# A graph network and a slice attention: the graph layers reordered, their products in three fp32r passes, and a column of ones

**Trace summary.** One profiled execution on the slowest core, in us unless ns is written; L12 is line 12 of the kernel. 1 busy time (PEld: TensorE's weight loads), 2 busy tenths in 40 slices (PEclk: granted clock), 3 DMA queues, 4 the chain that ended last, 5 costly groups with the idle time before them and its releaser, 6 DMA issues. The chain is left out here.

```text
span 5660.4 us, 153854 instructions
## 1 busy us (share of the span) xinstructions
PE 4941.6 (87%) x30148; PEld 3923.9 (69%) x30148; DVE 4554.1 (80%) x13641; ACT 3036.3 (54%) x10957; POOL 3182.6 (56%) x5235
## 2 busy tenths in 40 slices
PE   5999977760069998999989999999999999799999
PEld 2444432220058887888878888888888888599999
DVE  5999986659966665666679999999999999577777
ACT  3777753330034444444458887778777777333333
POOL 3666658874466665666657776667666766200000
PEclk9999989995589999999999999999999999799999
DMA  0000002219966665767744444444444444288888
GB/s 26 0 0 0 0 18 59 60 45 326 332 207 204 202 204 175 206 203 203 204 152 155 154 154 139 142 138 152 138 138 138 144 139 138 85 285 287 285 286 270
DMA packets 787874, 875.93 MB, mean 155 GB/s; under 512 B 102664, under 2 KB 655649, under 8 KB 787828
## 3 DMA queue, kind: packets, MB, share of 16 engines
q1 hardware_dynamic: 679908, 747.01, 41.6%
q0 software_dynamic: 56304, 77.18, 5.5%
q10 hardware_dynamic: 51616, 51.26, 2.6%
HBM read 592.86 MB, written 358.90 MB: 168 GB/s over the span
## 5 line engine op out<-in xcount | busy, mean ns | idle before, releaser
L1248 POOL DMA_INDIRECT others<-features,row x1173 | 1213.4, 1034 | 775.9 <-POOL row L1238 483.7
L1486 ACT ACTIVATE ex<-lg,nmx 128x64 f32<-128x64 f32 x3128 | 1039.2, 336 | 1.4 <-DVE nmx L1412 1.4
L1278 PE MATMUL ps_sum<-ident,scaled_own 128*128 128x128 f32 x2346 | 656.9, 280 | 378.7 <-DVE scaled_own L1163 361.6
L1282 PE MATMUL ps_sum<-pick,others 128*128 128x128 f32 x4692 | 857.0, 278 | 10.7 <-DMA others<-features,row 10.7
L1356 DVE SCALAR_TENSOR_TENSOR z<-ps_out,dinv,gb_sb 128x256 f32<-128x256 f32 x1173 | 564.6, 481 | 369.9 <-PE ps_out L1297 360.0
L1297 PE MATMUL ps_out<-gw_sb,sumT_all 128*128 128x256 f32 x3128 | 806.3, 380 | 0.0
L1282 PEld LDWEIGHTS ps_sum<-pick,others 128*128 128x128 f32 x4692 | 722.4, 194 | 35.6 <-DMA others<-features,row 11.6
L1469 ACT ACTIVATE y<-z,cinv 128x256 f32<-128x256 f32 x782 | 397.3, 508 | 649.3 <-DVE z L1356 643.1
L1322 PE MATMUL ps_tok<-xn,w 128*128 128x256 f32 x3128 | 739.3, 379 | 1.5 <-DVE w L1426 1.5
L1278 PEld LDWEIGHTS ps_sum<-ident,scaled_own 128*128 128x128 f32 x2346 | 333.0, 142 | 510.6 <-DVE scaled_own L1163 449.2
L1322 PEld LDWEIGHTS ps_tok<-xn,w 128*128 128x128 f32 x3128 | 591.4, 190 | 95.9 <-DVE w L1426 2.3
(11 more groups left out here) (266 smaller groups left out, 12709.5 us busy)
## 6 DMA issues: line engine op xcount, KB each, us to landing
own<-features SPq DMA_DIRECT2D x1173, 128.0 KB
features<-y SPq DMA_DIRECT2D x782, 128.0 KB
slice_weights<-w SPq DMA_DIRECT2D x391, 256.0 KB, 2.1
o_w<-slice_weights SPq DMA_DIRECT2D x195, 512.0 KB
x_rows<-y SPq DMA_DIRECT2D x391, 128.0 KB
xres<-in_x SPq DMA_DIRECT2D x390, 128.0 KB
o_x<-x_rows SPq DMA_DIRECT2D x195, 256.0 KB
out<-o_o SPq DMA_DIRECT2D x195, 256.0 KB
```

Source lines behind the costliest of these rows:

```text
L1248: nc.gpsimd.indirect_dma_start(out=others[b][:], out_offset=None, in_=source[0:NT * P, :], in_offset=bass.IndirectOffsetOnAxis(ap=row[:, r ...
L1278: nc.tensor.matmul(ps_sum[b][:, part], scaled_own[:, q, part], ident[:], is_transpose=True, start=True, stop=False)
L1282: last = nc.tensor.matmul(ps_sum[b][:, part], others[o][:, part], pick[:, q, :], start=False, stop=True)
L1486: nc.scalar.activation(ex[:, b, part], lg[:, b, part], ACT.Exp, bias=nmx[:, b, h:h + 1], accum_out=tot[:, b, h:h + 1]).then_inc(exp_done, 1)
```

**Starting point.**

| | us |
|---|---|
| time, median of 3 | 5693.95 (5690.72 to 5697.7) |
| profiled execution, its own time | 5662.2 |
| its span | 5660.4 |
| TensorE matmul busy | 4941.6 (87%) |
| VectorE busy | 4554.1 (80%) |
| ScalarE busy | 3036.3 (54%) |
| GpSimd busy | 3182.6 (56%) |
| granted TensorE clock, mean | 0.957 |

**Task.**

```python
def _gcn_conv(x, W, b, row, col, val, n):
    h = x @ W
    msg = val[:, None] * h[col]
    out = jax.ops.segment_sum(msg, row, num_segments=n)
    return out + b
...
    for W, b in ((W0, b0), (W1, b1), (W2, b2)):
        val = _gcn_norm(row, col, n)      # dinv[row] * cinv[col], from degrees
        x = jax.nn.relu(_gcn_conv(x, W, b, row, col, val, n))
...
    slice_weights = softmax((x_mid @ W_slice + b_slice) / temp, axis=-1)
    slice_norm = slice_weights.sum(axis=2)
    slice_token = einsum('bhnc,bhng->bhgc', fx_mid, slice_weights) / (slice_norm[..., None] + 1e-05)
    # attention among the 64 slice tokens of each head, then
    out_x = einsum('bhgc,bhng->bhnc', out_slice, slice_weights)
    return out_x.transpose(0, 2, 1, 3).reshape(B, N, INNER) @ W_out + b_out
...
x = x + gnn(layernorm(x));  x = x + ffn(layernorm(x))
```

**Change tried.**

- The layer-norm pass also multiplies by the first layer's weights (fp32) and scales by `cinv`; so each table in DRAM holds rows already multiplied.
- Graph layers 0 and 1 aggregate those rows, with `dinv` in the picking matrix (`slot_dinv`) and in `own_scale`, apply bias and ReLU on ScalarE on the transposed sums, split them into high and low parts, and multiply by the next layer's weights in three fp32r passes.
- The last layer has no product of its own: it aggregates untransposed, adds the node's own row on VectorE, and takes both biases (of the layer and of the logits) by a matmul of high and low parts.
- A column of ones behind `xn` gives the sum of the slice weights in the token matmul, which GpSimd summed before. The normalisation moves from VectorE to ScalarE.
- The weight stage and the degree stage make the parts and keep `slot_dinv`.

```diff
-        gw_last = [sb(f"gw_last_{part}", [P, FC, D], FP32R) for part in ("high", "low")]
+        gw_parts = [sb(f"gw_{part}", [P, LAYERS - 1, FC, D], FP32R) for part in ("high", "low")]
...
+                    def keep_values(g):
+                        dve.wait_ge(value_made, g.n + 1)
+                        k = tiles(g)
+                        V.tensor_copy(slot_dinv[:, bass.ds(g.n * G, k)],
+                                      slot_value[:, g.slot(2), 0:k]).then_inc(value_kept, 1)
...
-        layer_norm_pass(nc, x, tables[0], NT, LAST, D, minus_half, eps, cinv, sb, sem)
+        project_first(nc, x, tables[0], dict(NT=NT, LAST=LAST, D=D, FC=FC, minus_half=minus_half, ident=ident,
+                                             w=gw_sb[:, 0, :, :], cinv=cinv), sb, ps, sem)
...
+            # project_first, TensorE and ScalarE
+                def turn(t, p):
+                    for j in range(in_pair(t, p)):
+                        for f in range(FC):
+                            last = nc.tensor.transpose(ps_T[p][:, j, part], xn[:, t.slot(B), 2 * p + j, part],
+                                                       k["ident"][:])
+                def project(t, p):
+                    for j in range(in_pair(t, p)):
+                        for f in range(FC):
+                            last = nc.tensor.matmul(ps_out[p][:, j, :], xnT[:, p, j, f * P:(f + 1) * P],
+                                                    k["w"][:, f, :], start=(f == 0), stop=(f == FC - 1))
+                def copy_turned(t, p):
+                    nc.scalar.activation(xnT[:, p, 0:m, :], ps_T[p][:, 0:m, :], ACT.Copy).then_inc(turned_copied, 1)
+                def scale_out(t, p):
+                    for j in range(in_pair(t, p)):
+                        last = nc.scalar.activation(y[:, b, 2 * p + j, :], ps_out[p][:, j, :], ACT.Copy,
+                                                    scale=cinv[:, bass.ds(n, 1)])
...
+            # graph_layer
+                def project(t):
+                    for f in range(FC):
+                        last = split_product(nc, ps_out[b], [part[:, q, f * P:(f + 1) * P] for part in hT_parts],
+                                             [part[:, f, :] for part in k["w_parts"]], f == 0, f == FC - 1)
+                for t in steps(pe, -2, NT, G, end=NT, ahead=2, buffers=G):
+                    at(t, 2, aggregate)
+                    at(t, 0, project)
+                for t in steps(dve, -3, NT, B, end=NT, ahead=3):
+                    at(t, 3, pick_others)   # (iota == slot_node) * slot_dinv, 128 wide
+                    at(t, 1, low_part)      # hT - high, 256 wide
+                    at(t, 3, scale_own)     # own * own_scale, 256 wide
+                    at(t, 0, scale_out)     # ps_out * cinv, 256 wide
+                for t in steps(act, 0, NT, B):
+                    relu(t)                 # two of 128 wide, bias by partition
+                    high_part(t)            # copy to fp32r, 256 wide
...
+            # last_layer
+                def aggregate(t):
+                    nc.tensor.matmul(ps_sum[b], k["bias_pick"][:], k["gb_parts"][:], start=True, stop=False)
+                    nc.tensor.matmul(ps_sum[b], pick[:, q, :], others[o][:], start=False, stop=True).then_inc(sums, 1)
+                def logits(t):
+                    nc.tensor.matmul(ps_log[b], k["bias_pick"][:], k["blog_parts"][:], start=True, stop=False)
+                    for f in range(FC):
+                        last = split_product(nc, ps_log[b], [part[:, b, f * P:(f + 1) * P] for part in xnT],
+                                             [part[:, f, :] for part in k["wlog"]], False, f == FC - 1)
+                def tokens(t):
+                    for i in range(IC):
+                        last = nc.tensor.matmul(ps_tok[i], w[0:n, q, i * P:(i + 1) * P], xn[0:n, t.slot(X), :],
+                                                start=first, stop=final, skip_group_check=True)   # xn is D + 1 wide
+                for t in steps(pe, -4, NT + 2, G, end=NT, behind=2, ahead=4, buffers=G):
+                    at(t, 1, turn)
+                    at(t, 4, aggregate)
+                    at(t, -2, tokens)
+                    at(t, 1, logits)
-                def add_weights(t):
-                    nc.gpsimd.tensor_tensor(ws[0:n, :], ws[0:n, :], w[0:n, t.slot(B), :], ALU.add).then_inc(wsum_done, 1)
+                def add_own(t):
+                    V.scalar_tensor_tensor(z[:, b, :], own[:, q, :], k["own_scale"][:, bass.ds(t.n, 1)], ps_sum[b],
+                                           ALU.mult, ALU.add).then_inc(z_done, 1)
+                def normalise(t):   # ScalarE
+                    nc.scalar.activation(xn[:, t.slot(X), 0:D], y[:, t.slot(B), :], ACT.Identity, bias=shift[:, b, :],
+                                         scale=rstd[:, b, :]).then_inc(xn_done, 1)
```

More of the change, by code:

```diff
@@ L237, in gnn_ffn @@
         slot_lane = sb("slot_lane", [P, NT])
+        slot_dinv = sb("slot_dinv", [P, NT])
+        own_scale = sb("own_scale", [P, NT])
+        over = sb("over", [P, 1])
         src_i = sb("src_i", [P, KE], I32)
@@ L244, in gnn_ffn @@
         token_sum = sb("token_sum", [P, IC, D])
-        weight_sum = sb("weight_sum", [P, INNER])
+        norm = sb("norm", [P, IC])
         with Phase(nc) as c:
@@ L280, in _ @@
                         sp.dma_start(to, frm).then_inc(loaded, 16)
-                    with nc.allow_non_contiguous_dma("one small vector, once"):
+                    with nc.allow_non_contiguous_dma("small vectors, once"):
+                        for l in range(LAYERS):
+                            sp.dma_start(gbT[:, l, :], gb[l].rearrange("(f p) -> p f", p=P)).then_inc(loaded, 16)
                         sp.dma_start(bx_sb[:], b_x.rearrange("(h c) -> c h", c=C)).then_inc(loaded, 16)
@@ L812, in _ @@
                     dve.wait_ge(masked, 2)
+                    ch.link(V.tensor_tensor(own_scale[:], selfs[:], dinv[:], ALU.mult))
+                    ch.link(V.tensor_tensor(scratch[:], dinv[:], slot_dinv[:], ALU.subtract))
+                    ch.link(V.scalar_tensor_tensor(slot_dinv[:], scratch[:], over[:], slot_dinv[:], ALU.mult, ALU.add))
                 @block.sync
@@ L877, in layer_norm_pass @@
         eps_t = sb("ln_eps", [P, T], c=c)
+        ps_T = [ps(f"ln_psT{i}", [P, 2, D], c) for i in range(PAIRS)]
+        ps_out = [ps(f"ln_ps_out{i}", [P, 2, D], c) for i in range(PAIRS)]
         cleared = sem("ln_cleared", c)
@@ L891, in tiles, with in_pair @@
             return T if t.g is not None or t.at < NG - 1 else NT - (NG - 1) * T
+        def in_pair(t, p):
+            return min(2, tiles(t) - 2 * p)
         with nc.Block() as block:
@@ L905, in _ @@
                             sp.dma_start(xin[0:n, b, j, :], x[r0:r0 + n, :]).then_inc(x_in[b], 16)
+                for t in steps(sp, 0, NG, B):
+                    load(t)
             @block.gpsimd
@@ L912, in _ @@
                 for t in steps(pool, 0, NG, B):
-                    b, k = t.slot(B), tiles(t)
+                    b, m = t.slot(B), tiles(t)
                     pool.wait_ge(var_done, t.n + 1)
[L915 to L920, removed]
+                    s = scale[:, b, 0:m]
+                    nc.gpsimd.tensor_tensor(s, mv[:, b, 0:m, 1], eps_t[:, 0:m], ALU.add).then_inc(eps_added, 1)
+                    pool.wait_ge(eps_added, t.n + 1)
+                    nc.gpsimd.tensor_tensor(s, s, k["minus_half"][:, 0:m], ALU.pow).then_inc(scale_done, 1)
             @block.vector
@@ L959, in _ @@
                     else:
-                        r0, k = t.at * T * P, tiles(t)
-                        act.dma_start(to[r0:r0 + k * P, :].rearrange("(j p) n -> p j n", p=P),
-                                      y[:, b, 0:k, :]).then_inc(y_out[b], 16)
+                        r0, m = t.at * T * P, tiles(t)
+                        act.dma_start(to[r0:r0 + m * P, :].rearrange("(j p) n -> p j n", p=P),
+                                      y[:, b, 0:m, :]).then_inc(y_out[b], 16)
+                for t in steps(act, -1, NG + 1, B, end=NG, behind=1, ahead=1):
+                    for p in range(PAIRS):
+                        if p == 1:
+                            at(t, -1, store)
+                        at(t, 1, lambda u: copy_turned(u, p))
+                        at(t, 0, lambda u: scale_out(u, p))
                 for b in range(B):
@@ L1079, in _, with row_setter, set_out_rows, graph_layer @@
                         nc.tensor.matmul(ps_comb[:], same[:], feat[:], start=True, stop=True).then_inc(combined, 1)
[L1082 to L1089, removed]
+AHEAD, ROWS, RING = 8, 4, 16
+def row_setter(nc, pool, row, slot_row, row_made, NT, passed):
+    def set_out_rows(t):
+        r, n = t.slot(RING), min(ROWS, NT - t.at) if t.g is None else ROWS
+        nc.gpsimd.tensor_copy(row[:, r:r + n], slot_row[:, bass.ds(t.n, n)]).then_inc(row_made, 1)
```

(148 more changed lines are left out.)

465 lines of the change are left out of this document (213 added, 252 removed).

**Forecast.** TensorE was taken to bound the changed stages, transfers the layer-norm pass before the change. 5694 + 125 - 90 - 275 + 15 = 5469 us, range 5370 to 5575, faster by over 0.2% at 0.94.

**Effect.** Change in run time: -4.1%.

| | before | after |
|---|---|---|
| time, median of 4, us | 5692.34 (5663.83 to 5697.7) | 5456.03 (5452.45 to 5457.76) |
| profiled execution, its own time, us | 5662.2 | 5454.82 |
| its span, us | 5660.4 | 5453.1 |

The ratio is 0.9594, with a 95% interval of 0.9562 to 0.9626: 236 us less. The change is faster, near the 5469 us that were predicted. Stages are cut at an instruction that both programs have at the start of each (a clearing of a buffer on GpSimd, or, for the slice tokens, VectorE's first step on the sums of the slice weights).

What follows compares the result with a forecast made beforehand.

Steps and rivals of the forecast that it cites:

- The layer-norm pass, forecast at +125 us: Layer-norm pass with the first graph layer's product: TensorE needs 426 us, 445 with fill and gaps, against 320 before: +125.
- The strongest way to slower: Layer-norm pass: TensorE stays at granted clock 0.51, 426 becomes about 850 us, kernel near 5980 us; slower given 0.04.
- Graph layers 0 and 1, forecast at -90 us: Graph layers 0 and 1: six fp32r passes replace four fp32 ones, could give back 118 us; taken as -90.
- The last layer, forecast at -275 us: Last graph layer: without its product and with a cheaper aggregate, a tile takes 4.35 us for 5.05: -275 us.
- TensorE's work from 4.80 to 4.19 us a tile: Last layer: product -0.72 us, aggregate 0.68 to 0.56, logits +0.23, so TensorE's busy time falls from 4.80 to 4.19 us.
- Gaps of 0.16 us a tile: Last layer: TensorE's 4.19 us busy time a tile was taken as 4.35 us with gaps.
- No other engine takes over: Last layer: VectorE loses three wide instructions, GpSimd the weights' sum, ScalarE stays near 3.8 us a tile; none takes over.
- Small parts: +15 us forecast: The weights' parts, the small loads and the kept degree values add about 15 us.
- The spreading back was to stay: Last stage, from 4880 us on: its time stays unchanged.

**Why the prediction was right in the total and wrong in two of its terms.**

The kernel went from 5692.34 to 5456.03 us. The main cause is TensorE's path in the last graph layer: the layer took 346 us less, 5.03 to 4.15 us for each of 391 tiles, because its product by the weights left it and because TensorE's gaps closed. Against this, 127 us were paid in the layer-norm pass, which took over the first layer's product.

The forecast of 5469 us was 13 us off, and that nearness was luck: it counted 90 us of gain in graph layers 0 and 1 that did not come, and missed 71 us of gain in the last layer.

**The layer-norm pass, forecast at +125 us: right, +126.7.** The forecast was that TensorE, idle there before, would need 1.09 us a tile for two transposes and a product of four fp32 records (the forecast calls them passes), and so bound a pass that transfers had bound. Measured, a tile takes 1.10 us, TensorE is busy for 427 of 430 us there, and the stage went from 321.1 to 447.8 us; the DMA share fell from 0.97 to 0.74. The time of the product was taken from the old graph layers' timeline, 0.87 us, at a high clock. For such a product the Trainium skill ("FP8 and Floating Point Precision", in TensorE Precision Notes) counts four passes through the array for true FP32. The trace agrees: four fp32 records of 256 columns, two for each half of the features, take 0.87 us, so a half takes as long as four passes of 0.109 us, and one fp32r pass of that width takes 0.12 us.

**The strongest way to slower, a low clock in that pass: it did not happen.** The pass showed a granted clock of about 0.5 before, that is 1.2 GHz, but with no TensorE work in it. With the product in it the granted clock is 0.99, 2.4 GHz: 0.50 from 1284 to 1294 us, where TensorE starts and is busy for 6.9 us, and 0.96 in the 10 us behind. So here the clock shown for a stretch in which the engine did nothing did not tell the price of work put there.

**Graph layers 0 and 1, forecast at -90 us: wrong, -0.1.** This is the step that failed: the forecast let the passes that TensorE was spared reach the end of the layer. It compared the engines' work per tile (TensorE 1.40 to 1.50 us, VectorE about 1.43) and let the larger one set the period. The sizes were good: run free, TensorE needs 1.38 us and VectorE 1.34. But the period stayed at 1.63 us (1.62 before), since the two do not run free. VectorE scales the output of one tile, then makes the low part and scales the own rows of a later tile, and the aggregate that waits for those rows stands on TensorE ahead of the product of the tile two further on; a turn through both engines takes 3.27 us and covers two tiles. With VectorE and the loads one tile further ahead, no instruction more or fewer, the two layers fell from 1298.8 to 1253.9 us and the kernel to 5407.57 us. There the gathers on GpSimd came next, at 1.56 us a tile; GpSimd's own pace was 1.52. Leaving only the gathers out left 1.61 us, so they were not the first limit; the longer look ahead and no gathers together gave 1.384 us a tile and 1109.0 us for the two layers.

Hence the three passes by themselves brought nothing: with the product put back to fp32 alone the kernel took 5451.7 us, its ratio to the kernel before 0.961 (0.9594 to 0.9627) beside 0.9594 (0.9562 to 0.9626). TensorE's spared time became a wait: in graph layer 0 it was busy for 624 us of 636 with fp32 and for 593 with the three passes. The high and low parts put one more instruction on ScalarE and one on VectorE, and the one on VectorE, 0.42 us, lies in the loop.

**The last layer, forecast at -275 us: right in kind, too small, -345.9.** The forecast had three parts.

- TensorE's work from 4.80 to 4.19 us a tile. Measured 4.79 to 4.145. The product was taken as 0.72 us. With six such passes put back into the changed layer the kernel took 5732.77 us, 277 us more, 0.71 us a tile. That bears out the size, and it shows that TensorE is all that bounds the layer now. The 12 us by which this part fell short lie, as far as an estimate shows, in the 4.80: from start to start the work of before adds up to about 4.70 us (medians of its timeline: transposes 0.22, aggregate 0.66, product 0.70, logits 1.39, tokens 1.73), so its busy time held about 0.09 us of short waits, and they went as well.
- Gaps of 0.16 us a tile were kept (4.35 for 4.19), with no wait named that would cause them. This is the term that was mis-sized: they fell from 0.24 us a tile to 0.01. It is 0.15 x 391 = 59 of the 71 us by which the term missed. The gap before came between the transpose of the normalised rows and the logits that need its high and low parts from ScalarE and VectorE. The change puts the token product of another tile, 1.7 us, into that time. With only that order undone the kernel took 5621.83 us, 166 us more, with the gap back at the same wait. So the order is needed; whether it would be enough with VectorE as loaded as before, no run shows. The forecast did not speak of the order of the steps on TensorE, though the diff shows it.
- No other engine takes over: right. VectorE's busy share there fell from 94% to 83%, and TensorE is at 99.8%.

**Small parts: +15 us forecast, +4.6 measured** ahead of the layer-norm pass. The spreading back was to stay and took 7.4 us more: 1.867 instead of 1.847 us a tile of 16 TensorE records, at the same granted clock of 0.99 and the same DMA share of 0.86. The cause is open. All kernels with an edit of the changed one have it too (781.7 to 783.8 us for the end of the kernel, against 775.9), so it belongs to the changed program.

On the 236 us between the medians: the trace of before was taken of a run of 5662.2 us, and its runs lie from 5642.33 to 5697.7 us, those of the changed kernel within 5.3 us. The stage table explains 207 us; in which stage the slower runs of before spend the rest is open.

**What to carry to other kernels.**

When two engines hand tiles to each other in both directions, work out the loop as well as each engine's work: add the times of one turn, with the instructions that stand in program order between the wait and the signal, and divide by the number of tiles that the turn covers. Here the sign was a steady stretch with TensorE busy for 93%, VectorE for 83%, and each waiting for the other; less work on TensorE brought nothing, and one tile more of look ahead brought 45 us. On an engine that bounds the stage, put a long independent piece of work between a step and the step that needs its result back from other engines: here undoing that order alone cost 166 us.

**What the runs showed of the hardware that had not been expected.**

- Where fp32r passes follow fp32 records, the recorded starts shift and the time does not. In the changed graph layer the first fp32r pass starts 0.14 us after a pair of fp32 records that otherwise takes 0.22 (2000.32 and 2000.46), and its successor comes 0.20 us later and not 0.12 (2000.66): 0.34 us either way. In the last layer the token product seems to take 1.55 us and the bias pass behind it 0.42 (3600.82, 3602.37 and 3602.79), where the kernel before, with fp32 records behind the product, has 1.73 us for it and 0.23 for a pass of 512 columns (medians in 3500 to 3600 us): 1.97 and 1.96. So the price of such a pass is not read from the first one alone. With six added to each tile, each cost 0.12 us.
- For 256 columns the Trainium skill ("TensorE: Matmul & The Clock Gate", in Step-by-step: what each phase is for) has one column of the moving operand enter each cycle. At 2.4 GHz that makes an estimate of 0.107 us; the fp32r passes of that width in the trace take 0.12 us from start to start.
- A gather kept GpSimd for 1.09 us in the changed kernel and 1.04 us with the longer look ahead. Idle time of 0.30 us stood before a gather and 0.88 us behind each copy of four row numbers, whichever releaser the trace names. That makes 1.52 us a tile in 16 gathers without a longer wait, close under the 1.56 us of the layer, though GpSimd's busy share is only 70%.
